# Outputs of the second sequence behind the next pair's scores, and even B blocks copied out of their bank by ACT, in the scan of a two-layer network

## The chip, the cores and the metric

The kernel runs on one core of one Trainium2 chip. The metric is the device time of one execution in microseconds; the kernel before takes 1132.34 us, the median of 3 runs (1130.03 to 1136.43). TensorE (PE) multiplies matrices into eight PSUM banks, VectorE (DVE), ScalarE (ACT) and GpSimd (POOL) work on tiles in SBUF, and the first two of these also read the banks; SyncE (SP) starts DMAs. The engines run apart and wait for one another by semaphores.

## The reference

Eight sequences of 256 tokens with 256 features go through two layers, each a mixer and a feed-forward part, with layer norms and residual sums around them: a state space mixer with a gated feed-forward, a small mixture with low-rank experts, attention, and a mixture of 64 experts. The change is in the state space mixer. Cut to what matters:

```
zxbcdt = u @ in_proj_w.T                       # z, x, B, C, dt
xBC = causal_conv1d(xBC, conv_w, conv_b)       # 4 taps along the sequence, per channel
cb = einsum('bcihn,bcjhn->bcijh', Cr, Br)      # scores, chunks of 128, 32 heads of 64 states
scores = where(mask, exp(cum_i - cum_j) * cb, 0)
y = einsum('bcijh,bcjhp->bcihp', scores, xr) + (part from earlier chunks)
y = (y + D * x) * silu(z + z_bias) @ out_proj_w.T
```

## The kernel before

Four rounds handle two sequences (512 tokens) each. In a round the scan comes first, in each round some 88 us long, then the other stages; the next round's first projections are made in the stages at the round's end.

The scan takes the 32 heads in 16 pairs, p = 0 to 15. A pair has a B block and a C block, each 128 channels by 512 tokens (two sequences of 256). TensorE projects B of every pair into bank 0 and C into bank 1 (`project_bc`, by way of `linear`, L957), two pairs ahead of their use. So the projection of pair p+1 into a bank waits until the block of pair p has been read out of it ("drained"); this wait is `plan.before` in `linear`.

The convolution is shared out. For each block ACT makes the first tap with the bias (`first_tap`, L1487) into the tile `bc` (part of `hf`). Then there are three cases:

- C of pairs 2 to 14: ACT also makes the product of the last tap (`tap_product`, L1496, into `yg`); DVE adds two taps out of the bank (L1825 and L1839), the second of which drains the bank; POOL adds ACT's product (L1714).
- B of odd pairs 3 to 13: the same, with `b_tap_product` (L1504, into `nmax`) and POOL's sum L1707.
- B of even pairs: DVE adds all three taps out of the bank (L1825), and the third drains it.

DVE starts C's taps only when ACT's product is there (`tap3`), and those of an odd B only with `b_tap3`.

A step g is one pair and one sequence, in the order (p, b = 0), (p, b = 1). For each step SP brings two rows of running sums, broadcast to all partitions, into one of four row tiles (`hf`, `dec`, `tmp`, `x`), as soon as the row tile's decays four steps earlier are done; POOL masks the rows (L1693 for b = 0, L1697 with `late_keys` for b = 1); ACT makes the decays from them (`decay`, L1542 and L1544, four instructions a step); TensorE makes the scores of the step (L1124, `states_times_queries`, 16 matmuls of 64 by 64 tiles); DVE multiplies scores and decays (L2085) into one of four tiles `sc`; TensorE adds the outputs (`add_y`, L1141 and L1144, 16 instructions for one sequence of two pairs).

The order of each engine is written out by hand. TensorE, for each pair p up to 13: wait for pair p's blocks; scores of both steps; projection of pair p+2, B then C; and if p is odd, the outputs of pairs p-1 and p, both sequences. ACT, for each step g: the decays of step g+1, then the first tap of pair p+2 (B at b = 0, C at b = 1), then the product if there is one. DVE, for each step: at even g the taps of C; the product of scores and decays; at odd g the taps of B of pair p+2. At step 20 DVE also makes the output of the first half of the channels (L2046, L2053).

Of the kernel before, what the change touches and what calls it, by code (L numbers as in the profile page):

```python
# [5 lines left out]
ALU = mybir.AluOpType  # L6
# [103 lines left out]
def sandwich(nc, A, out):  # L110
    with ExitStack() as ctx:
# [14 lines left out]
        def signal(name, per):  # L126
            return Signal(sem(name), per)
# [96 lines left out]
        sg = xc  # L224

        shared_taps = list(range(3, PAIRS - 1, 2))
        first_product = nmax[:, :, :, :].rearrange("p a i q -> p (a i q)").rearrange("p (b l) -> p b l", b=SEQS)[:, :, TAPS - 1:SEQ]
        last_product = yg[:, 1, :].rearrange("p (b l) -> p b l", b=SEQS)[:, :, TAPS - 1:SEQ]

# [186 lines left out]
        conv_sum = signal("conv_sum", PAIRS - 3)  # L416
        b_tap3 = signal("b_tap3", len(shared_taps))
        b_conv_sum = signal("b_conv_sum", len(shared_taps))
        decayed = signal("decayed", 64)
        masked = signal("masked", 64)  # L420
        y_added = signal("y_added", 64)
# [574 lines left out]
        def _(pe):  # L996
# [81 lines left out]
            for r in range(ROUNDS):  # L1078
# [78 lines left out]
                for p in range(PAIRS):  # L1157
                    for w in range(2):
                        if p < PAIRS - 1:
                            pe.wait_ge(*plan.drained(("BC", p, w), r))  # L1160
                            if w == 1 and p >= 2:
                                pe.wait_ge(conv_sum.sem, conv_sum.at(r, p - 1))
                            if w == 0 and p in shared_taps:
                                pe.wait_ge(b_conv_sum.sem, b_conv_sum.at(r, shared_taps.index(p) + 1))
                    if p + 2 < PAIRS:
                        for b in range(2):
                            states_times_queries(2 * p + b)
                        if p + 2 == PROJ_PAIRS[1]:
                            pe.wait_ge(w_proj[2], 16)
                        for w in range(2):  # L1170
                            project_bc(p + 2, w)
                        if p % 2 == 1:
                            for b in range(2):
                                add_y(p, b)
                    else:
                        b = p - (PAIRS - 2)
                        for i in range(2):
                            g = 2 * (PAIRS - 2) + 2 * b + i
                            if b == 0 and i == 1:
                                for w in range(2):  # L1180
                                    pe.wait_ge(*plan.drained(("BC", PAIRS - 1, w), r))
                            states_times_queries(g)
                            if b == 1 and i == 0:
                                add_y(*steps[g - 1])
                    if p == 0:

                        for c in range(DC):
                            pe.wait_ge(*plan.before(("Y", c), r))
                            pe.matmul(plan[("Y", c)][:, :], zeros_bf[:, :], zeros_wide, start=True,
                                      stop=False, skip_group_check=True).then_inc(plan.fills(("Y", c)), 1)  # L1190
# [242 lines left out]
        def _(act):  # L1433
# [50 lines left out]
            for r in range(ROUNDS):  # L1484
                def first_tap(key, dst, j):
                    act.wait_ge(*plan.full(key, r))
                    act.activation(dst, plan[key][:, :], ACT.Identity, bias=conv_b[:, j:j + 1],  # L1487
                                   scale=conv_w[:, j, TAPS - 1:TAPS]).then_inc(tap0.sem, 1)
# [9 lines left out]
                def b_tap_product(p):  # L1498

                    key, n = ("BC", p, 0), shared_taps.index(p)  # L1500
                    if n > 0:
                        act.wait_ge(b_conv_sum.sem, b_conv_sum.at(r, n))
                    x = plan[key][:, :].rearrange("p (b l) -> p b l", b=SEQS)[:, :, 0:SEQ - TAPS + 1]
                    act.activation(first_product, x, ACT.Copy, scale=conv_w[:, 2 + p, 0:1]).then_inc(b_tap3.sem, 1)  # L1504

                for c in range(DC):
                    first_tap(("X", c), xc[:, c, :], c)
# [40 lines left out]
                for g in range(2 * PAIRS):  # L1548
                    p, b = steps[g]
                    if g + 1 < 2 * PAIRS:  # L1550
                        decay(g + 1)
                    if p + 2 < PAIRS:
                        first_tap(("BC", p + 2, b), bc[:, (p + 2) % 3, b, :], 2 + 16 * b + p + 2)
                        if b == 0 and p + 2 in shared_taps:
                            b_tap_product(p + 2)
                        if b == 1 and p + 2 < PAIRS - 1:
                            tap_product(p + 2)
# [186 lines left out]
        def _(dve):  # L1744
# [89 lines left out]
            def tap_and_drain(r, s, key, dst, j):  # L1834
# [4 lines left out]
                dve.scalar_tensor_tensor(d, x, conv_w[:, j, TAPS - 1 - s:TAPS - s], d, ALU.mult, ALU.add)\  # L1839
                    .then_inc(plan.drains(key), 1)  # L1840

            last_tap = [0]

            def sum_dt(r):
# [118 lines left out]
            for r in range(ROUNDS):  # L1963
# [92 lines left out]
                def all_taps(p, w):  # L2056
                    if w == 1 and p < PAIRS - 1:
                        dve.wait_ge(tap3.sem, tap3.at(r, p - 1))
                        tap(r, 1, [bc_chunk(p, w)], taps_done)
                        tap_and_drain(r, 2, *bc_chunk(p, w))  # L2060
                        return
                    if w == 0 and p in shared_taps:
                        dve.wait_ge(b_tap3.sem, b_tap3.at(r, shared_taps.index(p) + 1))
# [370 lines left out]
```

## Time and profile before

| | |
|---|---|
| median of the runs | 1132.34 us (1130.03 to 1136.43) |
| profiled execution | 1130.17 us |
| its span, first to last instruction | 1128.4 us |
| PE, PEld busy | 1005.3 us (89%), 614.2 us (54%) |
| DVE, ACT, POOL busy | 789.1 (70%), 544.6 (48%), 388.2 us (34%) |
| mean granted TensorE clock | 0.971 of full speed |

The profiled execution is 1.8 us longer than its span and 2.2 us under the median of the runs. PE is TensorE's matmuls and PEld its weight loads, which overlap. Busy shares are means over stages with different limits, and a matmul's end is modelled; what a change in the scan is worth is read from the scan, from what each engine waits for there. "Idle before" and "<-" in a row name the time that the engine waited and what ended the wait.

### The profile page before, as it was taken

How to read it: one execution, taken by the hardware profiler on the slowest of the kernel's cores; microseconds unless marked ns; L12 is line 12 of the kernel's file. 1: busy time of each engine (PE TensorE's matmuls, PEld its weight loads, DVE VectorE, ACT ScalarE, POOL GpSimd, SP SyncE). 2: the span in 40 equal slices, each digit the busy share in tenths (PEclk: the TensorE clock that was granted, in tenths of full speed). 3: DMA queues.
4: the chain of work that ended last, by engine and by line, in shares of the span. 5: the costliest groups of instructions: out<-in, count | busy, mean ns of one | idle time of the engine just before them, and what ended most of it. 6: DMA issues, size and time to landing. Idle time of an engine off the chain costs nothing.

```text
span 1128.4 us, 21206 instructions
## 1 busy us (share of the span) xinstructions
PE 1005.3 (89%) x7808; PEld 614.2 (54%) x7808; DVE 789.1 (70%) x1763; ACT 544.6 (48%) x1154; POOL 388.2 (34%) x601
## 2 busy tenths in 40 slices
PE   6899797899998998989998998988998998979666
PEld 3445545654454666654454666654555666647442
DVE  4888635678889655678888646678888536675435
ACT  3888521346887321446887221446887211431312
POOL 3567201132666011142665011132674101131652
PEclk9999999899999999999999999999999999988978
DMA  6899300003444000003433000004445504005557
GB/s 213 312 297 297 109 1 19 1 2 99 148 133 130 1 1 19 20 2 123 139 133 117 1 1 19 20 2 132 134 140 169 142 1 112 20 1 150 161 213 297
DMA packets 74743, 113.64 MB, mean 101 GB/s; under 512 B 6167, under 2 KB 64670, under 8 KB 73744
## 3 DMA queue, kind: packets, MB, share of 16 engines
q1 hardware_dynamic: 71952, 104.48, 29.0%
q0 software_dynamic: 1536, 3.60, 1.0%
q10 hardware_dynamic: 1152, 4.19, 0.9%
q8 instruction: 63, 1.03, 0.4%
q14 instruction: 40, 0.33, 0.1%
HBM read 93.46 MB, written 19.40 MB: 100 GB/s over the span
## 4 chain that ended last, share of the span: by engine, by line
PE 53%; DVE 21%; ACT 11%; issue 8%; POOL 5%; DMA 1%; SPq 0%; DVEq 0%; POOLq 0%; ACTq 0%
PE bank L957 19%; DVE hf L1825 8%; PE bank L1033 5%; DVE turned_p L2085 4%; PE bank L1238 3%; PE bank L1280 3%; ACT hf L1487 2%; PE bank L1324 2%; PE bank L1327 2%; PE bank L970 2%; ACT dec L1542 2%; POOL rs L1651 2%; PE bank L1379 1%; PE bank L948 1%; ACT nmax L1504 1%
## 5 line engine op out<-in xcount | busy, mean ns | idle before, releaser
L957 PE MATMUL bank<-uT,w_in 128*128 128x512 f32 (+1 forms) x584 | 272.1, 607 | 15.7 <-DVE hf L1825 13.0
L1825 DVE SCALAR_TENSOR_TENSOR hf<-bank,conv_w,hf 128x510 f32<-128x510 f32 (+2 forms) x232 | 169.5, 744 | 35.9 <-ACT yg L1496 27.7
L957 PEld LDWEIGHTS bank<-uT,w_in 128*128 128x128 f32 (+1 forms) x584 | 102.5, 188 | 133.9 <-issue 87.4
L1651 POOL TENSOR_TENSOR rs<-ve,half 128x2 f32<-128x2 f32 x56 | 38.9, 695 | 294.5 <-DVE ve L1969 294.5
L1487 ACT ACTIVATE hf<-bank,conv_b,conv_w 128x512 f32<-128x512 f32 x128 | 98.7, 771 | 62.4 <-PE bank L957 62.4
L1124 PE MATMUL bank<-hf 64*64 64x128 f32 (+3 forms) x2048 | 89.9, 307 | 13.9 <-issue 8.0
L1124 PEld LDWEIGHTS bank<-hf 64*64 64x64 f32 x2048 | 75.1, 135 | 44.4 <-issue 29.9
L957 PE MATMUL bank<-uT,w_gu 128*128 128x512 f32 x224 | 99.0, 593 | 0.0
L1465 ACT ACTIVATE xc<-bank 128x512 f32<-128x512 f32 x44 | 26.3, 597 | 114.0 <-PE bank L957 77.1
L2266 DVE TENSOR_REDUCE nmax<-bank 128x2 f32<-128x256 f32 (+1 forms) x128 | 65.4, 553 | 20.3 <-PE bank L1327 18.1
L1714 POOL TENSOR_TENSOR hf<-hf,yg 128x506 f32<-128x506 f32 x52 | 65.9, 1267 | 25.3 <-DVE hf L1839 21.4
L957 PEld LDWEIGHTS bank<-uT,w_gu 128*128 128x128 f32 x224 | 42.4, 190 | 46.6 <-issue 45.9
L2085 DVE TENSOR_TENSOR turned_p<-dec,bank 128x768 f32<-128x768 f32 x64 | 58.6, 947 | 5.8 <-ACT dec L1544 5.0
L1441 ACT ACTIVATE uT<-bank 128x512 f32<-128x512 f32 x16 | 9.6, 597 | 106.8 <-PE bank L948 106.8
L1033 PE MATMUL bank<-uT_moe,w_sgu 128*128 128x256 f32 x256 | 60.1, 391 | 0.0
L2112 DVE TENSOR_TENSOR hf<-xc,bank 128x512 f32<-128x512 f32 x32 | 22.0, 687 | 54.3 <-PE bank L957 38.2
L1238 PE MATMUL bank<-w_dn,hf 128*128 128x256 f32 x256 | 56.2, 380 | 3.6 <-issue 3.6
L1839 DVE SCALAR_TENSOR_TENSOR hf<-bank,conv_w,hf 128x508 f32<-128x508 f32 x76 | 56.8, 747 | 2.7
L1033 PEld LDWEIGHTS bank<-uT_moe,w_sgu 128*128 128x128 f32 x256 | 50.3, 197 | 12.3 <-issue 5.7
L1697 POOL TENSOR_TENSOR x<-x,late_keys 128x256 f32<-128x256 f32 x64 | 46.7, 751 | 27.2 <-DMA x<-cum_dram 27.0
L1238 PEld LDWEIGHTS bank<-w_dn,hf 128*128 128x128 f32 x256 | 48.4, 190 | 13.1 <-issue 6.8
L1697 POOL TENSOR_TENSOR dec<-dec,late_keys 128x256 f32<-128x256 f32 x56 | 39.8, 732 | 33.6 <-DMA dec<-cum_dram 33.6
(343 smaller groups left out, 2121.1 us busy)
## 6 DMA issues: line engine op xcount, KB each, us to landing
hf<-cum_dram SPq DMA_DIRECT2D x32, 384.0 KB, 3.6
dec<-cum_dram SPq DMA_DIRECT2D x32, 384.0 KB, 3.6
tmp<-cum_dram SPq DMA_DIRECT2D x32, 384.0 KB, 3.6
x<-cum_dram SPq DMA_DIRECT2D x32, 384.0 KB, 3.5
y_dram<-xf SPq DMA_DIRECT2D x16, 512.0 KB, 6.0
w_in<-in_w_in SPq DMA_DIRECT2D x1, 3584.0 KB, 11.4
w_in<-in_w_egu SPq DMA_DIRECT2D x6, 512.0 KB, 9.3
w_in<-y_dram ACTq DMA_DIRECT2D x5, 512.0 KB, 10.6
```

What stands on the lines that cost most here:

```text
L957: mm = pe.matmul(plan[key][0:n, :], w[:, k, cols], uT[:, k, :], start=k == 0, stop=k == DC - 1)
L1033: mm = pe.matmul(plan.of(key, d)[:, i * HALF:(i + 1) * HALF], w_sgu[:, k, o + i * P:o + (i + 1) * P], uT_moe[:, k, j * HALF:(j + 1) * HALF ...
L1124: return pe.matmul(cb[keys, e, first:(SEQ, TRI)[j // 2]], B[:, o + j * KEYS:o + (j + 1) * KEYS], C[:, o + j * KEYS:o + SEQ], start=True, s ...
L1238: mm = pe.matmul(plan[("F", j)][:, i * D:(i + 1) * D], hf[:, f, t * P:(t + 1) * P], w_dn[:, f, :], start=f == 0, stop=f == FF // P - 1)
L1487: act.activation(dst, plan[key][:, :], ACT.Identity, bias=conv_b[:, j:j + 1], scale=conv_w[:, j, TAPS - 1:TAPS]).then_inc(tap0.sem, 1)
L1651: pool.tensor_tensor(rs[:, cols], ve[:, cols], half[:, cols], ALU.pow).then_inc(rstd_ready.sem, 1)
L1697: pool.tensor_tensor(diagonal, diagonal, late_keys[:, :].unsqueeze(1).broadcast_to([P, 2, P]), ALU.add).then_inc(masked.sem, 1)
L1714: pool.tensor_tensor(x, x, last_product, ALU.add).then_inc(conv_sum.sem, 1)
L1825: ins = dve.scalar_tensor_tensor(d, x, conv_w[:, j, TAPS - 1 - s:TAPS - s], d, ALU.mult, ALU.add)
L1839: dve.scalar_tensor_tensor(d, x, conv_w[:, j, TAPS - 1 - s:TAPS - s], d, ALU.mult, ALU.add)\
L2085: dve.tensor_tensor(sc[g % 4], dec[:, d:d + 2, :], both_cb[g % 2][:, :, 0:TRI], ALU.mult).then_inc(plan.drains(("CB", p, b)), 1)
L2266: ins = dve.tensor_reduce(nmax[:, n // 4 % 2, i, col:col + 33:32], S[:, :, cols], AX.X, ALU.max, negate=True)
```

## The change

Two parts, both in the scan.

TensorE: for odd p, the outputs of the second sequence (`add_y(p, 1)`) no longer follow those of the first; they come in the next pair's turn, after its scores and ahead of its projection. For p = 13, the last odd pair with a projection, both stay together.

B of even pairs 2 to 14: behind its first tap ACT copies the whole block from the bank into the tile `nmax` (`copy_raw`), and this copy now drains bank 0. DVE makes the three taps from the copy (`taps_from_raw`), and a new signal, `raw_taps`, tells that they are done. The tile is the one that holds the products of the odd B, so the copy waits for POOL's sum of the odd pair before, and the product of an odd B waits for `raw_taps`. TensorE's scores of an even pair wait for `raw_taps` as well.

```diff
 # TensorE, loop over pairs
+                            if w == 0 and p in raw_pairs:
+                                pe.wait_ge(raw_taps.sem, raw_taps.at(r, raw_pairs.index(p) + 1))
...
+                        if p % 2 == 0 and p > 0:
+                            add_y(p - 1, 1)
                         for w in range(2):
                             project_bc(p + 2, w)
                         if p % 2 == 1:
-                            for b in range(2):
-                                add_y(p, b)
+                            add_y(p, 0)
+                        if p == PAIRS - 3:
+                            add_y(p, 1)
 # ACT
                 def b_tap_product(p):
                     key, n = ("BC", p, 0), shared_taps.index(p)
-                    if n > 0:
-                        act.wait_ge(b_conv_sum.sem, b_conv_sum.at(r, n))
+                    act.wait_ge(raw_taps.sem, raw_taps.at(r, raw_pairs.index(p - 1) + 1))
...
+                def copy_raw(p):
+                    key, n = ("BC", p, 0), raw_pairs.index(p)
+                    if n > 0:
+                        act.wait_ge(b_conv_sum.sem, b_conv_sum.at(r, n))
+                    act.activation(raw_b, plan[key][:, :], ACT.Copy).then_inc(plan.drains(key), 1)
...
                         first_tap(("BC", p + 2, b), bc[:, (p + 2) % 3, b, :], 2 + 16 * b + p + 2)
+                        if b == 0 and p + 2 in raw_pairs:
+                            copy_raw(p + 2)
 # DVE
+            def taps_from_raw(r, p):
+                dst, j = bc[:, p % 3, 0, :], 2 + p
+                raw = raw_b.rearrange("p (b l) -> p b l", b=SEQS)
+                dve.wait_ge(*plan.drained(("BC", p, 0), r))
+                for s in range(1, TAPS):
+                    d = dst.rearrange("p (b l) -> p b l", b=SEQS)[:, :, s:SEQ]
+                    ins = dve.scalar_tensor_tensor(d, raw[:, :, 0:SEQ - s], conv_w[:, j, TAPS - 1 - s:TAPS - s], d,
+                                                   ALU.mult, ALU.add)
...
+                        ins.then_inc(raw_taps.sem, 1)
...
+                    if w == 0 and p in raw_pairs:
+                        taps_done[0] += 1
+                        taps_from_raw(r, p)
+                        return
```

ACT's order in the kernel before, from the first tap of an even B (bank0 into `hf`) to the product of the C of the same pair (bank1 into `yg`); `dec<-tmp` are decays of one step:

```order
L1487 ACTIVATE hf<-bank0,conv_b,conv_w 128x512
L1542 ACTIVATE dec<-tmp,cum_tok 128x256
L1544 ACTIVATE dec<-tmp,cum_tok 128x128
L1542 ACTIVATE dec<-tmp,cum_tok 128x256
L1544 ACTIVATE dec<-tmp,cum_tok 128x128
L1487 ACTIVATE hf<-bank1,conv_b,conv_w 128x512
L1496 ACTIVATE yg<-bank1,conv_w 128x2x253
```

The same place in the changed kernel (its lines are numbered anew, L1495 is `first_tap`, L1518 the copy):

```order
L1495 ACTIVATE hf<-bank0,conv_b,conv_w 128x512
L1518 ACTIVATE nmax<-bank0 128x512
L1556 ACTIVATE dec<-tmp,cum_tok 128x256
L1558 ACTIVATE dec<-tmp,cum_tok 128x128
L1556 ACTIVATE dec<-tmp,cum_tok 128x256
L1558 ACTIVATE dec<-tmp,cum_tok 128x128
L1495 ACTIVATE hf<-bank1,conv_b,conv_w 128x512
L1504 ACTIVATE yg<-bank1,conv_w 128x2x253
```

One instruction has come in, between B's first tap and everything that ACT does for the same pair's C.

TensorE's order before, from the outputs of the first sequence (`turned_p` and `u` are the two tiles `sc` of b = 0, `h1` is the second of b = 1) to the scores of the next, even pair's first step (bank2_3):

```order
L1141 MATMUL bank6_7<-turned_p,x_pad 32x256 x2
L1141 MATMUL bank6_7<-u,x_pad 32x256 x2
L1144 MATMUL bank6_7<-turned_p,x_pad 32x128 x2
L1144 MATMUL bank6_7<-u,x_pad 32x128 x2
L1141 MATMUL bank6_7<-turned_p,x_pad 32x256 x2
L1141 MATMUL bank6_7<-h1,x_pad 32x256 x2
L1144 MATMUL bank6_7<-turned_p,x_pad 32x128 x2
L1144 MATMUL bank6_7<-h1,x_pad 32x128 x2
L1124 MATMUL bank2_3<-hf 64x256 x2
```

In the changed kernel, from the last scores of the even pair (bank4_5, L1127) to its projection (L960, bank0 is B and bank1 is C); the outputs are L1144 and L1147:

```order
L1127 MATMUL bank4_5<-hf 64x256 x2
L1127 MATMUL bank4_5<-hf 64x192 x2
L1127 MATMUL bank4_5<-hf 64x64 x2
L1127 MATMUL bank4_5<-hf 64x128 x2
L1144 MATMUL bank6_7<-turned_p,x_pad 32x256 x2
L1144 MATMUL bank6_7<-h1,x_pad 32x256 x2
L1147 MATMUL bank6_7<-turned_p,x_pad 32x128 x2
L1147 MATMUL bank6_7<-h1,x_pad 32x128 x2
L960 MATMUL bank0<-uT,w_in 128x512 x2
L960 MATMUL bank1<-uT,w_in 128x512 x2
```

The second sequence's four rows have moved from ahead of the even pair's scores to behind them, ahead of the even pair's projection.

## Rows read from the trace of the kernel before

**Rows 1.** The page, costliest groups: projections and taps; busy, mean, idle before, releaser.
```profile
L957 PE MATMUL bank<-uT,w_in 128*128 128x512 f32 (+1 forms) x584 | 272.1, 607 | 15.7 <-DVE hf L1825 13.0
...
L1825 DVE SCALAR_TENSOR_TENSOR hf<-bank,conv_w,hf 128x510 f32<-128x510 f32 (+2 forms) x232 | 169.5, 744 | 35.9 <-ACT yg L1496 27.7
```

**Rows 2.** Chain of waits from 309 to 321 us: start, length, what.
```profile
309.22 2.00 PE bank L957 x4
...
320.85 0.70 PE bank L957
```

**Rows 3.** TensorE in order of time: start, length, line, out<-in, count, idle before.
```profile
302.77 1.32 PE L1124 MATMUL bank<-hf 64*64 64x256 f32 x32
304.02 3.70 PE L957 MATMUL bank<-uT,w_in 128*128 128x512 f32 x8
307.65 1.32 PE L1124 MATMUL bank<-hf 64*64 64x256 f32 x32
309.22 3.81 PE L957 MATMUL bank<-uT,w_in 128*128 128x512 f32 x8 [0.25 <-DVE hf L1825]
312.97 0.41 PE L1141 MATMUL bank<-turned_p,x_pad 128*32 128x256 f32 x2
...
314.40 1.32 PE L1124 MATMUL bank<-hf 64*64 64x256 f32 x32
```

**Rows 4.** Weight loads of TensorE, in order of time, around the C projection.
```profile
311.05 0.30 PEld L957 LDWEIGHTS bank<-uT,w_in 128*128 128x128 f32 x2 [0.67 <-DVE hf L1839]
```

**Rows 5.** ACT in order of time, the same stretch.
```profile
304.58 0.40 ACT L1544 ACTIVATE dec<-dec,cum_tok 128x128 f32<-128x128 f32 x1
306.04 0.78 ACT L1487 ACTIVATE hf<-bank,conv_b,conv_w 128x512 f32<-128x512 f32 x1 [1.07 <-PE bank L957]
306.72 0.50 ACT L1542 ACTIVATE dec<-tmp,cum_tok 128x256 f32<-128x256 f32 x1
...
308.10 0.76 ACT L1487 ACTIVATE hf<-bank,conv_b,conv_w 128x512 f32<-128x512 f32 x1
308.77 0.67 ACT L1496 ACTIVATE yg<-bank,conv_w 128x506 f32<-128x506 f32 x1
```

**Rows 6.** DVE in order of time, the same stretch.
```profile
306.85 2.31 DVE L1825 SCALAR_TENSOR_TENSOR hf<-bank,conv_w,hf 128x510 f32<-128x510 f32 x3
309.47 0.75 DVE L1825 SCALAR_TENSOR_TENSOR hf<-bank,conv_w,hf 128x510 f32<-128x510 f32 x1 [0.30 <-ACT yg L1496]
310.25 0.75 DVE L1839 SCALAR_TENSOR_TENSOR hf<-bank,conv_w,hf 128x508 f32<-128x508 f32 x1
```

**Rows 7.** Groups by line and shape, whole span: busy us, mean ns, idle before.
```profile
L1441 ACT ACTIVATE uT<-bank 128x512 f32<-128x512 f32 x16 | 9.6, 597 | 106.8 <-PE bank L948 106.8
...
L2009 DVE SCALAR_TENSOR_TENSOR x<-h,rs,xin 128x256 f32<-128x256 f32 x16 | 7.0, 482 | 6.5 <-POOL rs L1651 6.5
...
L2197 DVE SCALAR_TENSOR_TENSOR x<-bank,rs,x 128x256 f32<-128x256 f32 x16 | 7.0, 480 | 6.5 <-POOL rs L1651 6.5
...
L2053 DVE TENSOR_TENSOR yg<-yg,sz 128x512 f32<-128x512 f32 x4 | 5.4, 1358 | 0.1
...
L2053 DVE TENSOR_TENSOR yg<-yg,sz 128x256 f32<-128x256 f32 x8 | 3.4, 426 | 0.3
```

**Rows 8.** GpSimd in order of time, beside DVE's product of line 2053.
```profile
338.83 1.87 POOL L1697 TENSOR_TENSOR x<-x,late_keys 128x256 f32<-128x256 f32 x2
```

**Rows 9.** GpSimd in order of time, in the stretch of rows 3.
```profile
308.94 1.41 POOL L1697 TENSOR_TENSOR dec<-dec,late_keys 128x256 f32<-128x256 f32 x2 [1.63 <-DMA dec<-cum_dram]
```

**Rows 10.** TensorE at the end of round 1's scan: sixteen output matmuls, then scores.
```profile
366.41 0.64 PE L1141 MATMUL bank<-turned_p,x_pad 128*32 128x256 f32 x8 [0.29 <-DVE turned_p L2085]
...
367.19 0.87 PE L1124 MATMUL bank<-hf 64*64 64x256 f32 x16
```

**Rows 11.** TensorE at the projection of pair 13 in round 1.
```profile
344.87 3.70 PE L957 MATMUL bank<-uT,w_in 128*128 128x512 f32 x8 [0.71 <-DVE hf L1825]
```

**Rows 12.** Who waited for whom, TensorE in round 0's scan: us, times, longest.
```profile
PE bank L1124 <- DVE hf L1825: 1.7, 1, 1.7
```

More of the change, by code:

```diff
@@ L226, in sandwich @@
         shared_taps = list(range(3, PAIRS - 1, 2))
+        raw_pairs = list(range(2, PAIRS - 1, 2))
+        raw_b = nmax[:, :, :, :].rearrange("p a i q -> p (a i q)")
         first_product = nmax[:, :, :, :].rearrange("p a i q -> p (a i q)").rearrange("p (b l) -> p b l", b=SEQS)[:, :, TAPS - 1:SEQ]
@@ L418, in sandwich @@
         b_conv_sum = signal("b_conv_sum", len(shared_taps))
+        raw_taps = signal("raw_taps", len(raw_pairs))
         decayed = signal("decayed", 64)
@@ L1500, in b_tap_product @@
                     key, n = ("BC", p, 0), shared_taps.index(p)
+                    act.wait_ge(raw_taps.sem, raw_taps.at(r, raw_pairs.index(p - 1) + 1))
+                    x = plan[key][:, :].rearrange("p (b l) -> p b l", b=SEQS)[:, :, 0:SEQ - TAPS + 1]
+                    act.activation(first_product, x, ACT.Copy, scale=conv_w[:, 2 + p, 0:1]).then_inc(b_tap3.sem, 1)
+                def copy_raw(p):
+                    key, n = ("BC", p, 0), raw_pairs.index(p)
                     if n > 0:
                         act.wait_ge(b_conv_sum.sem, b_conv_sum.at(r, n))
-                    x = plan[key][:, :].rearrange("p (b l) -> p b l", b=SEQS)[:, :, 0:SEQ - TAPS + 1]
-                    act.activation(first_product, x, ACT.Copy, scale=conv_w[:, 2 + p, 0:1]).then_inc(b_tap3.sem, 1)
+                    act.activation(raw_b, plan[key][:, :], ACT.Copy).then_inc(plan.drains(key), 1)
                 for c in range(DC):
@@ L1840, in tap_and_drain @@
                     .then_inc(plan.drains(key), 1)
+            def taps_from_raw(r, p):
[6 more added lines that the diff above has]
+                                                   ALU.mult, ALU.add)
+                    if s < TAPS - 1:
+                        link(ins)
+                    else:
+                        ins.then_inc(raw_taps.sem, 1)
             last_tap = [0]
```

## The prediction

> **What bounds the kernel now.** I read the page's costliest groups first, then the chain of waits, then the instructions of each engine through one repeat of the scan in round 1.
>
> The page says where the prize lies: the projections of line 957 leave TensorE idle for 15.7 us, and 13.0 of these end on a tap of line 1825 [rows 1]. The same tap group waits 27.7 us on the ACT product of line 1496 [rows 1]; so the taps themselves mostly wait for ACT. The scan repeats every two pairs. In the chain of waits the repeat runs from the projection of an odd pair (pair 7, 309.22) to that of the next odd pair (pair 9, 320.85): 11.63 us [rows 2]. It closes through the three taps of the even pair's B block, because bank 0 comes free with the third.
>
> On TensorE the scores of pair 5 start at 307.65 and the projection of pair 7 only at 309.22, after an idle 0.25 us [rows 3]. Scores hand over to a projection after 1.25 us when nothing waits (302.77 to 304.02, [rows 3]), so the wait costs 0.31. That is what the change goes for. But there is a second wait 1.83 us later: the C half of the projection loads its weights at 311.05, released by line 1839 [rows 4]. That is the second tap of C of pair 6, which frees bank 1. The reader must see that this wait has its own chain. ACT waits for TensorE until 306.04 and then runs without a break: first tap of B6, four decays, first tap of C6 at 308.10, product of C6 at 308.77, done at 309.43 [rows 5]. DVE has finished B6's three taps (306.85 plus 2.31) at 309.16, idles 0.30 for that product, starts C6 at 309.47 and frees bank 1 at 311.00 [rows 6]. From 311.05 TensorE has no further wait until B8 is full. So the repeat is closed twice, with nearly equal lengths: through B6's taps on DVE, and through B6, decays and C6 on ACT.
>
> **The change part by part.**
>
> *Copy of B by ACT.* It sits exactly in the second chain, between the first tap of B6 and the decays. A plain copy of this shape takes 597 ns [rows 7]; ACT overlaps about 0.10 of an instruction with the next (306.04 plus 0.78 against 306.72, [rows 5]), so it moves what follows by 0.49. Bounds: 0.49 and 0.68, the first tap's own spacing; I take 0.49, the nearest shape and function. ACT's idle 1.07 us does not hide it: that lies before B6 is full, not behind it. The product of C6 is then done at 309.92, C6's taps start at 309.96, and bank 1 is free at 311.49 instead of 311.00. The projection of B7 may start 0.31 earlier, at 308.91, is through at 310.62, and C7 stands and waits for 0.9 us. What comes behind is later by **0.49 per repeat**; the 0.31 is given back entirely, since the scores, outputs and the next B are queued behind C7 on TensorE.
>
> *Taps from the copy.* The count stays three. A tap from SBUF costs what one from PSUM costs: 482 against 480 ns for the same operation with both sources [rows 7]. They start when the copy is done, 306.72 + 0.60 + 0.03 = 307.35 instead of 306.85, and end at 309.66, 0.30 before C6 can start. So up to 0.30 of further delay on DVE is free.
>
> *Contention with GpSimd.* The new taps read two SBUF tensors, the old ones one. The trace has one such instruction beside GpSimd in the scan: the product of line 2053 takes 1358 ns in full width and 426 in half width [rows 7], at least 0.5 more than twice the half; the add on GpSimd that it meets takes 1.87 a pair [rows 8], where a pair alone takes 1.41 [rows 9]. By this row each meeting costs both sides about 0.5. The Trainium skill says the same on its page "SBUF — State Buffer", section "Who interferes with whom": a VectorE instruction with two SBUF inputs and a GpSimd instruction that reads SBUF exclude each other for whole instructions. The trace agrees with that (1358 against 426 ns); without such a rule the term here would be nothing.
> Does a meeting take place? The pair of late-key adds starts at 308.94, when its row has landed [rows 9]; the DMA is started by the decays that end at 304.98 [rows 5]. These come a whole repeat before the next B in ACT's order, so a repeat longer by 0.6 brings the adds 0.6 earlier against the taps: about 308.3, in the middle of taps at 307.35 to 309.66. Bounds per repeat: nothing (the adds land behind the taps, or within the 0.30) and 1.1 (both adds, 1.41, ahead of a tap, less 0.30). I take two meetings of 0.3 each, since the adds can use the pauses between taps, less the 0.30: **0.30**. GpSimd's own delay meets no one: the mask made there is used a repeat's half later.
>
> *Outputs of the second sequence moved.* They go from behind the first half of the outputs to behind the next scores, in six places a round. Work is the same. A group of 32 takes 1.43 (312.97 to 314.40, [rows 3]); 16 take 0.78 with their hand-over (366.41 to 367.19, [rows 10]), so two groups 1.57: **0.14 more** per repeat. Bounds 0.09 and 0.25, for hand-overs not seen. They stay ahead of the next B projection, so the repeat's path is not shortened; the scores and their products start 0.65 earlier, where DVE is not late anyway.
>
> *New waits.* On ACT the product of B7 waits for the taps of B6, since both use one tile; these end at 309.66, and B7 is not full before 310.6. The copy of B8 waits for GpSimd's sum of B7, which belongs to the other half of the repeat; behind it stand the decays and C8, so any delay there would add to the 0.49. TensorE's scores of pair 6 wait for its taps, 309.66, and come after 313. None of the three is late; I count nothing.
>
> Sum of a repeat: 0.49 + 0.14 + 0.30 = 0.93. A round has seven odd pairs from 3 to 15, six repeats. Five count in full: 4.65. The fifth repeat holds the output of the first half on DVE and is long already: it ends at 344.87 after a wait of 0.71 [rows 11], 12.39 us after 320.85 + 11.63. The new length of 12.56 costs 0.2 there. At the first odd pair a wait on B goes and one on C comes: nothing. A round: 4.85; rounds 1 to 3: 14.6. In round 0 rows land late, beside the weights: two repeats have waits of other origin (1.7 once, [rows 12]) that take up about 0.5 each, and the adds come behind the taps: 5 times 0.63 less 1.0, 2.2. Together 16.8. The profiled execution took 1130.2, the median of the runs shown is 1132.3; 1147.0 and 1149.1. I say **1148**.
>
> **Rivals.**
> *No meeting with GpSimd.* The adds land behind or between the taps; what speaks for it is the slack of 0.30 and landing times that vary. Repeat 0.63, round 3.2: 11.8 in all, 1143.
> *GpSimd's adds hold the taps for their whole length.* With both adds (1.41, [rows 9]) ahead of a tap the repeat grows by 0.49 + 0.14 + 1.1 = 1.73, a round by 9, three rounds and round 0 by 29: 1160. For it: DVE's 1358 ns and GpSimd's 1.87 us both look like one waiting for the other's end [rows 7, 8]. Against it: it needs both adds ahead of taps in every repeat, and a longer repeat moves the adds on, out of the taps. The page named above ("SBUF — State Buffer" of the Trainium skill, the same section) would have it so wherever an add comes first.
> *The wait on B is the bound and the copy is hidden.* Then the 13.0 us of [rows 1] go, and the reloads behind C (0.11 a repeat, 2.6), less 24 splits at 0.14 (3.4): 12 faster, 1120. For it: the chain of waits names B's taps in each repeat, and ACT idles 1.07 per repeat. Against: DVE waits for ACT's product of C6, not ACT for DVE. It decides if the product of C6 were done more than 0.49 before DVE wants it; the trace has it 0.30 late.
> *No change.* The copy's delay of C is made up, as 0.31 at B and the earlier scores, with only the splits left: within 5 us of before. Needs a path from the scores to C7 that the rows don't show.
>
> **How the numbers follow.** A measurement of this kernel can tell about 0.5%, 5.7 us, from no change. Forecast (12 to 21 us slower) 0.47; no meeting 0.25; the lock 0.13; no change 0.09; faster 0.06. The first three are all slower; with a little of the second falling under 5.7 us: slower 0.83, same 0.11, faster 0.06. The range must leave out 0.2: 1138 (no meeting, and half of the term of the copy given back) to 1159 (the lock nearly in full).
>
> **What would show it.** In the profile after: line 957 waits for line 1839 or its like (C) where it waited for 1825 (B), about 0.9 to 1.2 each, some six to seven a round; ACT's 128x512 copy at 597 ns directly behind the first tap of even B; its decays 0.49 later against that tap; a repeat of 12.3 to 12.6. Taps that read the copy with a mean above 0.75, or the adds of line 1697 above 0.75, show the meeting. Were the wait on C no longer than 0.2 us, the second chain would not be one, and the forecast falls with it.

## The result, and the profile after

The changed kernel takes 1147.42 us (median of 4 runs, 1142.97 to 1149.45) against 1132.47 beside it (4 runs): a ratio of 1.013, 95% interval 1.0108 to 1.0152. It is 15 us slower; the forecast was 1148. Its profiled execution took 1148.3 with a span of 1146.5, 18.1 longer than before. The four scans, each from the matmul of zeros that opens the outputs to the first output projection, hold 14.9 of the 18.1 (345.6 before, 360.5 after). The other 3.2 lie in the stretches between, which the change doesn't touch; their sum is 782.8 before and 786.0 after, and 781.0 to 787.3 over the profiles below, whatever the edit.

The end of a scan, from the start of its last projection matmul to the first output projection, takes 8.4 us in both kernels where TensorE's clock granted in its last 5.4 us is 1.00 (2.4 GHz), and 9.4 to 9.6 where the mean is 0.68, in part the lower level (1.2 GHz). Both profiles have it low in rounds 2 and 3 and full in rounds 0 and 1, so the 14.9 is free of it; the experiments below have it low in one to three rounds. What lowers it is open: before the change TensorE idles 1.99 us ahead of scores near the end of round 1 (364.44), where the clock stays, and of round 2 (615.76), where it falls.

The page of the kernel after, costliest groups, columns as in [rows 1]:

```profile
L960 PE MATMUL bank<-uT,w_in 128*128 128x512 f32 (+1 forms) x584 | 277.2, 609 | 25.7 <-DVE hf L1855 23.2
...
L1865 DVE SCALAR_TENSOR_TENSOR hf<-nmax,conv_w,hf 128x510 f32<-128x510 f32 (+2 forms) x84 | 73.5, 875 | 25.0 <-ACT nmax L1518 23.1
...
L1713 POOL TENSOR_TENSOR dec<-dec,late_keys 128x256 f32<-128x256 f32 x56 | 49.5, 903 | 22.0 <-DMA dec<-cum_dram 21.9
```

The wait on B of [rows 1] (13.0, on line 1825) has gone; 23.2 us of waiting for line 1855, C's second tap, stand in its place. The taps from the copy (L1865) take 875 ns where taps from a bank take 742, and those of GpSimd's late-key adds that write to `dec`, 732 before, take 903.

TensorE in order of time in round 1, the rows that answer [rows 3]:

```profile
303.32 1.98 PE L960 MATMUL bank<-uT,w_in 128*128 128x512 f32 x4
306.27 1.98 PE L960 MATMUL bank<-uT,w_in 128*128 128x512 f32 x4 [0.97 <-DVE hf L1855]
...
314.64 1.32 PE L1127 MATMUL bank<-hf 64*64 64x256 f32 x32
315.90 1.98 PE L960 MATMUL bank<-uT,w_in 128*128 128x512 f32 x4
318.85 1.98 PE L960 MATMUL bank<-uT,w_in 128*128 128x512 f32 x4 [0.96 <-DVE hf L1855]
...
328.47 1.98 PE L960 MATMUL bank<-uT,w_in 128*128 128x512 f32 x4
```

An odd pair's projection is now in two parts. B starts 1.26 behind the scores (314.64 to 315.90), so nothing waits for bank 0 any more. Four matmuls on, C waits 0.96. From one odd B to the next it is 12.58 and 12.57, where it was 11.63.

ACT, the same stretch, answering [rows 5]:

```profile
313.04 0.78 ACT L1495 ACTIVATE hf<-bank,conv_b,conv_w 128x512 f32<-128x512 f32 x1 [1.75 <-PE bank L960]
313.71 0.59 ACT L1518 ACTIVATE nmax<-bank 128x512 f32<-128x512 f32 x1
314.19 0.51 ACT L1556 ACTIVATE dec<-tmp,cum_tok 128x256 f32<-128x256 f32 x1
...
315.57 0.77 ACT L1495 ACTIVATE hf<-bank,conv_b,conv_w 128x512 f32<-128x512 f32 x1
```

The copy takes 0.59 and the next decay starts 0.48 behind its start. From B's first tap to C's it is 2.53 us, against 306.04 to 308.10, 2.06, in [rows 5]: 0.47 later.

DVE and then GpSimd in the same stretch, one instruction to a row:

```profile
314.33 0.75 DVE L1865 SCALAR_TENSOR_TENSOR hf<-nmax,conv_w,hf 128x510 f32<-128x510 f32 x1 [1.15 <-ACT nmax L1518]
315.12 1.10 DVE L1865 SCALAR_TENSOR_TENSOR hf<-nmax,conv_w,hf 128x508 f32<-128x508 f32 x1
316.25 1.10 DVE L1865 SCALAR_TENSOR_TENSOR hf<-nmax,conv_w,hf 128x506 f32<-128x506 f32 x1
317.27 0.73 DVE L1841 SCALAR_TENSOR_TENSOR hf<-bank,conv_w,hf 128x510 f32<-128x510 f32 x1
```

```profile
314.87 0.80 POOL L1713 TENSOR_TENSOR dec<-dec,late_keys 128x256 f32<-128x256 f32 x1 [0.73 <-DMA dec<-cum_dram]
315.64 1.17 POOL L1713 TENSOR_TENSOR dec<-dec,late_keys 128x256 f32<-128x256 f32 x1
```

The adds start in the first tap. That tap keeps its 0.75; the second and the third take 1.10 each, and the pair of adds takes 1.94 instead of 1.41 [rows 9]. The rows take turns: an instruction that starts while one of the other engine runs ends a fixed time behind that one's end. The first add ends 0.59 behind the first tap (315.67 against 315.08), the second tap 0.55 behind that add (316.22), the second add 0.59 behind that tap (316.81), the third tap 0.54 behind that add (317.35). It is so in the whole run: the 26 taps that start while an add runs end 0.54 to 0.55 behind it, and an add that starts in a tap ends 0.58 to 0.59 behind it, unless its own 0.73 lasts longer. So the later one waits for the end of the earlier; what overlaps is the first 0.2 us of a tap's record (0.75 alone) and the first 0.14 of an add's (0.73 alone).

The three taps take 3.02 together, where three from the bank took 2.31 [rows 6], and the 0.30 that DVE idled ahead of C's first tap in [rows 6] is used up: the row at 317.27 has no wait, and starts 0.08 ahead of the third tap's end.

### The profile page after: what moved, and what is told of

Same layout as the page of the kernel before. It is cut to its first block, busy times and chain, and to the rows that moved or that the text cites. A ratio compares the mean times of both kernels' runs of the same rounds, so it can differ in the third digit from the quotient of the medians.

```text
span 1146.5 us, 21234 instructions
## 1 busy us (share of the span) xinstructions
PE 1014.4 (88%) x7808; PEld 611.9 (53%) x7808; DVE 798.9 (70%) x1763; ACT 557.6 (49%) x1182; POOL 404.8 (35%) x601
## 3 DMA queue, kind: packets, MB, share of 16 engines
q8 instruction: 63, 1.03, 0.4%
## 4 chain that ended last, share of the span: by engine, by line
PE 59%; DVE 18%; issue 9%; ACT 8%; POOL 3%; DMA 2%; SPq 0%; DVEq 0%; POOLq 0%; ACTq 0%
PE bank L960 21%; PE bank L1036 4%; PE bank L1127 3%; PE bank L1288 3%; PE bank L1144 3%; DVE hf L1865 3%; DVE hf L1841 3%; PE bank L1246 2%; PE bank L1332 2%; PE bank L973 2%; PE bank L1335 2%; PE bank L1051 2%; DVE hf L1855 2%; POOL rs L1667 2%; PE bank L951 1%
## 5 line engine op out<-in xcount | busy, mean ns | idle before, releaser
L960 PE MATMUL bank<-uT,w_in 128*128 128x512 f32 (+1 forms) x584 | 277.2, 609 | 25.7 <-DVE hf L1855 23.2
L960 PEld LDWEIGHTS bank<-uT,w_in 128*128 128x128 f32 (+1 forms) x584 | 101.7, 188 | 150.8 <-issue 95.4
L1495 ACT ACTIVATE hf<-bank,conv_b,conv_w 128x512 f32<-128x512 f32 x128 | 98.5, 770 | 59.8 <-PE bank L960 59.8
L1841 DVE SCALAR_TENSOR_TENSOR hf<-bank,conv_w,hf 128x510 f32<-128x510 f32 (+2 forms) x148 | 107.3, 742 | 16.2 <-ACT yg L1504 13.5
L1127 PE MATMUL bank<-hf 64*64 64x128 f32 (+3 forms) x2048 | 89.7, 307 | 12.4 <-issue 8.0
L960 PE MATMUL bank<-uT,w_gu 128*128 128x512 f32 x224 | 99.0, 593 | 0.0
L1127 PEld LDWEIGHTS bank<-hf 64*64 64x64 f32 x2048 | 75.1, 134 | 42.7 <-ACT nmax L1518 18.3
L1865 DVE SCALAR_TENSOR_TENSOR hf<-nmax,conv_w,hf 128x510 f32<-128x510 f32 (+2 forms) x84 | 73.5, 875 | 25.0 <-ACT nmax L1518 23.1
L2300 DVE TENSOR_REDUCE nmax<-bank 128x2 f32<-128x256 f32 (+1 forms) x128 | 65.4, 553 | 20.3 <-PE bank L1335 18.1
L960 PEld LDWEIGHTS bank<-uT,w_gu 128*128 128x128 f32 x224 | 42.3, 190 | 46.6 <-issue 45.9
L1036 PE MATMUL bank<-uT_moe,w_sgu 128*128 128x256 f32 x256 | 57.6, 379 | 0.0
L1713 POOL TENSOR_TENSOR dec<-dec,late_keys 128x256 f32<-128x256 f32 x56 | 49.5, 903 | 22.0 <-DMA dec<-cum_dram 21.9
```

What stands on the lines that cost most here:

```text
L960: mm = pe.matmul(plan[key][0:n, :], w[:, k, cols], uT[:, k, :], start=k == 0, stop=k == DC - 1)
L1036: mm = pe.matmul(plan.of(key, d)[:, i * HALF:(i + 1) * HALF], w_sgu[:, k, o + i * P:o + (i + 1) * P], uT_moe[:, k, j * HALF:(j + 1) * HALF ...
L1127: return pe.matmul(cb[keys, e, first:(SEQ, TRI)[j // 2]], B[:, o + j * KEYS:o + (j + 1) * KEYS], C[:, o + j * KEYS:o + SEQ], start=True, s ...
L1713: pool.tensor_tensor(diagonal, diagonal, late_keys[:, :].unsqueeze(1).broadcast_to([P, 2, P]), ALU.add).then_inc(masked.sem, 1)
L1841: ins = dve.scalar_tensor_tensor(d, x, conv_w[:, j, TAPS - 1 - s:TAPS - s], d, ALU.mult, ALU.add)
L1865: ins = dve.scalar_tensor_tensor(d, raw[:, :, 0:SEQ - s], conv_w[:, j, TAPS - 1 - s:TAPS - s], d, ALU.mult, ALU.add)
```

## The experiments

Each was timed beside the kernel before; the brackets behind a ratio are its 95% interval. "Repeat" is from one odd pair's projection to the next in round 1.

**The split alone.** The kernel before, with the outputs of the second sequence moved and no copy.

```diff
+                        if p % 2 == 0 and p > 0:
+                            add_y(p - 1, 1)
                         for w in range(2):
                             project_bc(p + 2, w)
                         if p % 2 == 1:
-                            for b in range(2):
-                                add_y(p, b)
+                            add_y(p, 0)
+                        if p == PAIRS - 3:
+                            add_y(p, 1)
```

> The kernel before with the outputs of the second sequence moved behind the next pair's scores, and nothing else. My theory (C's chain through ACT closes the repeat as tightly as B's): the two hand-overs more cost 0.14 us a repeat, so the repeat of two pairs goes from 11.63 to 11.77 us in round 1, about 2 to 3 us in all, some 1135, a ratio of 1.002 to 1.003. Rival (the wait on B is the only bound and 0.31 us of it swallow the hand-overs): no change, repeat 11.63.

Measured: 1135.39, ratio 1.0028 [1.0012, 1.0044]. TensorE of this kernel:

```profile
311.48 3.82 PE L957 MATMUL bank<-uT,w_in 128*128 128x512 f32 x8 [0.25 <-DVE hf L1828]
...
323.25 3.81 PE L957 MATMUL bank<-uT,w_in 128*128 128x512 f32 x8 [0.24 <-DVE hf L1828]
```

The repeat is 11.77, 0.14 more than 11.63, and the wait on B is as long as before (0.25, [rows 3]): the moved outputs cost their hand-over and shorten no wait.

**The copy alone.** The changed kernel with the outputs of a pair together, as before (the diff above backwards).

> The changed kernel with the outputs of both sequences left together, as before. My theory: copy and contention make nearly all of the loss, repeat 12.43 us (12.57 less 0.14), about 1144 to 1145, ratio 1.010 to 1.011. Rival (the split makes the loss): near 1132, repeat 11.6.

Measured: 1139.2, ratio 1.0079 [1.006, 1.0099], less than expected. TensorE and DVE of this kernel in round 1, and then its TensorE in round 2:

```profile
312.31 1.98 PE L960 MATMUL bank<-uT,w_in 128*128 128x512 f32 x4
...
324.44 1.99 PE L960 MATMUL bank<-uT,w_in 128*128 128x512 f32 x4
```

```profile
310.75 2.67 DVE L1862 SCALAR_TENSOR_TENSOR hf<-nmax,conv_w,hf 128x510 f32<-128x510 f32 x3 [1.01 <-ACT nmax L1515]
313.37 0.75 DVE L1838 SCALAR_TENSOR_TENSOR hf<-bank,conv_w,hf 128x510 f32<-128x510 f32 x1
```

```profile
567.79 1.98 PE L960 MATMUL bank<-uT,w_in 128*128 128x512 f32 x4
...
580.23 1.98 PE L960 MATMUL bank<-uT,w_in 128*128 128x512 f32 x4
```

In round 1 the repeat is 12.13, the 0.49 of the copy and nothing more, although the adds do meet the taps: three take 2.67. GpSimd in the same stretch, and two steps of the chain of waits:

```profile
311.65 2.35 POOL L1710 TENSOR_TENSOR dec<-dec,late_keys 128x256 f32<-128x256 f32 x2 [0.96 <-DMA dec<-cum_dram]
```

```profile
312.75 0.59 ACT yg L1501
...
313.37 0.76 DVE hf L1838
```

Nothing waits for bank 0 here. The chain of waits runs from the copy (310.13) through the decays, C's first tap (312.08) and its product to C's taps (313.37): it is ACT's side that sets this repeat. Only one tap is longer, since here the adds start at 311.65, in the second of the three. One longer tap (0.35) fits into what DVE has to spare, the idle 0.30 and the 0.08 by which a tap that need not wait starts ahead of the end of the one before. In three repeats of round 2 the adds start in the first tap, two taps are longer, and the repeat is 12.44 to 12.51. The meeting is thus priced in steps: free for one longer tap, 0.3 for two. My expectation had no such step.

**The copy as mere work.** The kernel before, with a copy on ACT that nobody reads; it stands where the change has it, and the taps of an even B still read the bank and start behind it.

```diff
...
+                        if b == 0 and p + 2 in raw_pairs:
+                            copy_raw(p + 2)
```

> The kernel before, with ACT's copy of even B added as a mere load: nobody reads it, the taps still read the bank and drain it, and DVE is let go after the copy instead of after the first tap. My theory: what costs is the 0.49 us on ACT ahead of C; no second SBUF source, so no contention, taps stay at 0.745; repeat 12.12 us, about 10 us in all, 1142, ratio 1.009. C waits no longer than B here. Rival (ACT's idle 1.07 us a repeat hides the copy; the loss comes from the new taps): repeat 11.6 to 11.7, near 1133.

Measured: 1137.18, ratio 1.0064 [1.0046, 1.0082]. TensorE of this kernel:

```profile
311.42 3.82 PE L959 MATMUL bank<-uT,w_in 128*128 128x512 f32 x8 [0.73 <-DVE hf L1838]
...
323.54 3.82 PE L959 MATMUL bank<-uT,w_in 128*128 128x512 f32 x8 [0.73 <-DVE hf L1838]
```

The repeat is 12.12, as expected, and the second to the fourth repeat of all four rounds are as long: 0.49 of ACT work behind B's first tap costs 0.49, with no new taps, no GpSimd and no split. It doesn't tell the two chains apart, though: B's taps start behind the copy here and hold bank 0 as much longer, so the wait on B has grown from 0.25 to 0.73. The copy alone tells them apart. The total is less than expected, 5.8 us for about 10: rounds 1 to 3 have five repeats longer by about 0.5 each, but in round 0 all six together grew by 0.5, beside the two long ones (13.03 and 12.61 before), and the clock at a scan's end was low in one round where it was low in two before, 1.2 us.

**No late-key adds.** The changed kernel with the adds replaced by a fill, which reads nothing; so the masking of late keys is left out.

```diff
-                        pool.tensor_tensor(diagonal, diagonal, late_keys[:, :].unsqueeze(1).broadcast_to([P, 2, P]),
-                                           ALU.add).then_inc(masked.sem, 1)
+                        pool.memset(diagonal, 1e30).then_inc(masked.sem, 1)
```

> The changed kernel with GpSimd's late-key adds replaced by a memset of the same shape, which writes the same places and reads nothing (the second sequence's diagonal blocks get no decay rows this way, its scores there are zero). My theory: the taps from the copy stop meeting the adds and are back at 0.745 us (0.875 in the changed kernel), the repeat falls from 12.57 to 12.27 in rounds 1 to 3, 4 to 5 us less than the changed kernel, about 1143, ratio 1.009. Rival (contention is absorbed, copy and split are all): repeat and time as in the changed kernel, 1147.

Measured: 1140.17, ratio 1.0079 [1.0062, 1.0095]. The page and TensorE of this kernel:

```profile
L1864 DVE SCALAR_TENSOR_TENSOR hf<-nmax,conv_w,hf 128x510 f32<-128x510 f32 (+2 forms) x84 | 63.6, 758 | 24.6 <-ACT nmax L1518 22.6
```

```profile
315.39 1.98 PE L960 MATMUL bank<-uT,w_in 128*128 128x512 f32 x4
...
327.66 1.98 PE L960 MATMUL bank<-uT,w_in 128*128 128x512 f32 x4
```

The taps fall from 875 to 758 ns and the repeat from 12.57 to 12.27, as expected; the time is 3 us under the expected 1143. But this also empties GpSimd's queue, so the next run leaves all its work in.

**The adds held.** The changed kernel, with the adds of an even pair's second step made only when the taps are done.

```diff
                     pool.wait_ge(crow_in[g % CROWS], ...)
+                    if g % 2 == 1 and g // 2 in raw_pairs:
+                        pool.wait_ge(raw_taps.sem, raw_taps.at(r, raw_pairs.index(g // 2) + 1))
```

> The changed kernel with one wait more: GpSimd makes its two late-key adds of an even pair's second step only when the three taps from the copy are done. No work is added or left out; the adds are only moved to where VectorE reads banks. Theory (copy 0.49 + split 0.14 + 0.31 of taps and adds meeting in SBUF): the meeting goes, as it did when the adds were made something else, the repeat of rounds 1 to 3 falls from 12.57 to 12.27, the taps from the copy from 875 to about 760 ns, and the time from 1147 to about 1140 (ratio to before 1.008). Rival 1 (the held adds meet something else, or their decays come late and hold the products): repeat 12.5 or more, 1147 or over. Rival 2 (leaving the adds out shortened GpSimd's queue and that was the gain, not the meeting): repeat 12.57, 1147, though the taps read 760.

Measured: 1142.32, ratio 1.0093 [1.0064, 1.0123], a little over the expected 1140 (its profile has the clock at a scan's end low in three rounds, 1.2 us more than before). Its page, DVE and TensorE:

```profile
L1867 DVE SCALAR_TENSOR_TENSOR hf<-nmax,conv_w,hf 128x510 f32<-128x510 f32 (+2 forms) x84 | 63.4, 755 | 24.6 <-ACT nmax L1518 22.6
...
L1715 POOL TENSOR_TENSOR dec<-dec,late_keys 128x256 f32<-128x256 f32 x56 | 39.8, 730 | 48.5 <-DVE hf L1867 42.8
```

```profile
313.85 2.31 DVE L1867 SCALAR_TENSOR_TENSOR hf<-nmax,conv_w,hf 128x510 f32<-128x510 f32 x3 [1.15 <-ACT nmax L1518]
316.46 0.75 DVE L1843 SCALAR_TENSOR_TENSOR hf<-bank,conv_w,hf 128x510 f32<-128x510 f32 x1 [0.30 <-ACT yg L1504]
```

```profile
315.42 1.98 PE L960 MATMUL bank<-uT,w_in 128*128 128x512 f32 x4
...
327.68 1.98 PE L960 MATMUL bank<-uT,w_in 128*128 128x512 f32 x4
```

The same work in another order: taps at 755, adds at 730, three taps in 2.31, DVE's idle 0.30 back, and the repeat at 12.26. From the first tap to C's it is 2.61 here and 2.94 in the changed kernel; the 0.33 between them is the 0.31 of the repeat. Both rivals (another meeting, and GpSimd's shorter queue as the cause) fall.

**C's tap ahead, without the change.** The kernel before; in steps with a C block ACT makes the first head's decay, then C's first tap and product, then the second head's decay.

```diff
...
+                    late = b == 1 and p + 2 < PAIRS - 1
                     if g + 1 < 2 * PAIRS:
-                        decay(g + 1)
+                        decay(g + 1, (0,) if late else (0, 1))
...
                             tap_product(p + 2)
+                        if late:
+                            decay(g + 1, (1,))
```

> The kernel before, with one order changed on ACT: behind the second step's first decay the first tap and the tap product of C come ahead of the decay of the second head, where both decays stood ahead before. Theory (what stands ahead of C's first tap on ACT is on the path that sets the repeat; C's bank is full about 0.35 us before its first tap starts): the tap starts about 0.35 us earlier, and C's wait of 0.67 us before the matmul shrinks until B's of 0.25 us or the product behind the late decay ends it: repeat 11.4 for 11.63, time 1127 to 1129 (ratio 0.996). Rival (the path is VectorE's, whose products now wait for the late second head): repeat 11.63 or over, ratio 1.000 or more.

Measured: 1127.12 (12 runs), ratio 0.9957 [0.994, 0.9974]: faster than both kernels. ACT, DVE, TensorE and its weight loads:

```profile
307.59 0.78 ACT L1487 ACTIVATE hf<-bank,conv_b,conv_w 128x512 f32<-128x512 f32 x1 [0.97 <-PE bank L957]
...
309.31 0.78 ACT L1487 ACTIVATE hf<-bank,conv_b,conv_w 128x512 f32<-128x512 f32 x1 [0.25 <-PE bank L957]
```

```profile
308.40 3.04 DVE L1828 SCALAR_TENSOR_TENSOR hf<-bank,conv_w,hf 128x510 f32<-128x510 f32 x4 [0.57 <-ACT hf L1487]
```

```profile
310.77 3.70 PE L957 MATMUL bank<-uT,w_in 128*128 128x512 f32 x8 [0.25 <-DVE hf L1828]
...
322.28 3.70 PE L957 MATMUL bank<-uT,w_in 128*128 128x512 f32 x8 [0.24 <-DVE hf L1828]
```

```profile
312.27 0.51 PEld L957 LDWEIGHTS bank<-uT,w_in 128*128 128x128 f32 x2 [0.35 <-DVE hf L1842]
```

C's first tap is 1.72 behind B's, where it was 2.06, and DVE goes from B's three taps into C's first without a pause. The repeat is 11.51; 11.4 was expected. The projection takes 3.70 again where the wait had made it 3.81 [rows 3], and that 0.11 is all there was to gain at C. The wait on B (0.25) stands as before: now it alone bounds the repeat. The four scans of this profile are 3.1 shorter than before; the median fell by 5.7, and where the other 2.6 come from is not shown.

**C's tap ahead, with the change.** The last two edits on the changed kernel.

> The changed kernel with both: the late-key adds held behind the taps from the copy, and C's first tap and tap product ahead of the second head's decay on ACT. Theory (the copy costs 0.49 because it pushes C's first tap, so that taking 0.8 of decay out of its way pays most of it back): repeat 11.8 to 11.9 where 12.27 is expected without it, time 1131 to 1135 (ratio 1.000 to 1.003). Rival (the copy's price is not C's place on ACT but the ACT time itself in the repeat, or the bank of B): repeat 12.2 or more, 1139 or more.

Measured: 1142.01 (1136.67 to 1144.27), ratio 1.0083 [1.005, 1.0116]. TensorE of the profiled execution, which took 1137.6:

```profile
302.62 1.98 PE L960 MATMUL bank<-uT,w_in 128*128 128x512 f32 x4
304.90 1.98 PE L960 MATMUL bank<-uT,w_in 128*128 128x512 f32 x4 [0.29 <-DVE hf L1860]
...
314.52 1.98 PE L960 MATMUL bank<-uT,w_in 128*128 128x512 f32 x4
```

The repeat did what the theory said: 11.90 for 12.26. The time did not: it is 7 to 11 us over the expectation. In the profile round 0 has one repeat of 13.25, and repeats of rounds 2 and 3 spread from 11.89 to 12.28. The four scans are 350.4 us together, 6.0 less than with the adds held (1.1 of it the clock at a scan's end), the stretches between 2.2 more. So a gain in the scans is shown; why most runs lie above the profiled one is open. That they lie apart by 8 us is not special to this edit: the four above 1140 have a mean granted clock of 0.963 to 0.967, the two below 0.968 and 0.973, and the runs of the kernel before beside them go from 1126.76 at 0.974 to 1136.24 at 0.964.

**C's tap ahead, with the copy alone.**

> The copy alone (outputs of a pair together, as before) with C's first tap and tap product ahead of the second head's decay. It tells whether the copy's 0.49 is C's place on ACT. Theory: where no add meets the taps, the repeat falls from 12.12 (copy alone) to 11.7 to 11.8, and where they meet it is 12.0 to 12.1; six repeats and four rounds make 1131 to 1137. Rival (ACT's time or the bank of B is the price, C's place is not): 12.1 without a meeting, 1139 or more.

Measured: 1141.07, ratio 1.0075 [1.0049, 1.0101], over the expected 1131 to 1137. TensorE, ACT and DVE of this kernel:

```profile
303.75 1.98 PE L960 MATMUL bank<-uT,w_in 128*128 128x512 f32 x4
...
316.13 1.98 PE L960 MATMUL bank<-uT,w_in 128*128 128x512 f32 x4
```

```profile
315.78 0.69 ACT L1501 ACTIVATE yg<-bank,conv_w 128x506 f32<-128x506 f32 x1
```

```profile
314.57 2.90 DVE L1865 SCALAR_TENSOR_TENSOR hf<-nmax,conv_w,hf 128x510 f32<-128x510 f32 x3 [1.26 <-ACT nmax L1515]
317.40 0.74 DVE L1841 SCALAR_TENSOR_TENSOR hf<-bank,conv_w,hf 128x510 f32<-128x510 f32 x1
```

ACT has C's product at 316.47 (315.78 plus 0.69), but DVE takes C at 317.40, because the taps from the copy stand ahead of C's in its order and run to then. The shortest repeats of this profile are 11.76 to 11.79, in the range expected without a meeting; most are 12.1 to 12.4. With C's product early DVE has nothing to spare, and each longer tap counts in full. So the copy delays C on two paths: on ACT ahead of C's first tap, and on DVE, whose taps of B start later by it and stand ahead of C's. Easing ACT alone shows the second. The time is over the expectation in part for another reason: the span is 12.3 longer than before, and 4.5 of that lie outside the scans.

## Why the prediction was right

*The copy, 0.49 a repeat:* right. In the changed kernel C's first tap is 0.47 later against B's, and the copy alone, where nothing waits for bank 0, made the repeat 0.50 longer by way of ACT. What carried it was the second chain, read from a wait of 0.67 in the weight loads [rows 4] and DVE's 0.30 [rows 6] at a time when the chain of waits and the page named B alone [rows 1, 2]. The projections' wait for B did go, and C's took its place.

*The split, 0.14:* right to the hundredth (11.77 for 11.63).

*The meeting with GpSimd, 0.30:* right in size, 0.31 by the adds held and 0.30 by the adds replaced. Two taps longer by 0.35 each, less 0.38 to spare (the idle 0.30 and the 0.08 above), is what the rows show. The direction of my reasoning on the place was right too: the adds come earlier against the taps, 0.54 behind their start (314.87 against 314.33) where they were 2.09 behind it (308.94 against 306.85, [rows 6, 9]). But the place that I worked out, 308.3 against 307.35, is 0.95 behind, in the second tap. The copy alone has the adds there (311.65 against 310.75, 0.90), and the term is nothing. So that the term came out is in part luck: the adds came 0.4 earlier than I had them, in the first tap. That I gave the case without a meeting 0.25 was fair; I had no means to place the adds to 0.3 us.

*The row that the 0.5 was read from:* I took the wrong partner. Line 2053's product (338.12, 1.31 long) starts while GpSimd's sum of line 1707 runs (337.61, 1.27 long) and ends 0.55 behind it; the adds of [rows 8] come after and wait for the product. A meeting takes from the later one what is left of the earlier, less the 0.2 or 0.14 that overlap, and not a fixed 0.5.

*The lock for whole instructions (the rival at 1160):* the rule was right, its price wrong. "SBUF — State Buffer" of the Trainium skill, section "Who interferes with whom", has the two kinds of instruction exclude each other and the later one wait for the earlier one's end. The trace agrees: in the changed kernel the later one ends 0.54 to 0.59 behind the earlier. But the rival set both adds ahead of one tap and charged their whole 1.41, less 0.30. Taps and adds take turns, the first tap is ahead of both adds, and each later tap waits for one add, of which part is over: 0.35 a tap. The taps are through at 317.35 and C starts 2.94 behind the first tap, where it was 2.62 [rows 6]: 0.32 a repeat for the rival's 1.1. My own reason for the smaller price, that the adds use the pauses between taps, is not what the rows show.

*The fifth repeat, +0.2:* wrong, it is nothing. TensorE of the changed kernel at the fifth and sixth repeat of round 1:

```profile
344.03 1.98 PE L960 MATMUL bank<-uT,w_in 128*128 128x512 f32 x4 [0.99 <-DVE hf L1855]
...
356.39 1.98 PE L960 MATMUL bank<-uT,w_in 128*128 128x512 f32 x4 [0.61 <-DVE hf L1855]
```

From C to C it is 12.36, as long as before (12.37 from C to C). DVE's output of the first half sets this repeat in both kernels: behind it DVE goes from its products into B's taps without a wait (352.22 in the changed kernel), so the copy is hidden. That the two lengths agree to 0.01 is chance, since B's wait ended the repeat before and C's ends it now. The sixth repeat, without a meeting, grew by 0.71, where I had 0.93.

*The new waits, nothing:* right. From 290 to 370 us TensorE waited for this alone (us, times, longest):

```profile
PE bank L960 <- DVE hf L1855: 6.3, 7, 1.1
```

On ACT the copy (313.71) and the product of the odd B (306.27) follow their first taps (313.04, 305.61) at once.

*The wait on B as the bound (the rival at 1120):* wrong for this kernel. It becomes the bound only where C's tap is moved ahead and the copy is not there.

*The first odd pair, nothing:* nearly. The first odd C starts 5.05 behind the matmul of zeros (288.64 to 293.69) where it was 5.21 before (282.67 to 287.88): 0.15 gained.

```profile
288.64 0.70 PE L1197 MATMUL bank<-zeros_bf 128*128 128x512 bf16 x2
...
293.69 1.98 PE L960 MATMUL bank<-uT,w_in 128*128 128x512 f32 x4 [1.10 <-DVE hf L1855]
```

*The sum.* Scans of rounds 0 to 3 grew by 2.1, 4.5, 4.4 and 4.0, together 14.9; I had 2.2 and three times 4.85, 16.8. The time agrees better than the sum, since I took the middle of two starting values; from the 1132.47 measured beside it, 16.8 more would be 1149.3. The 1.9 too many are mainly, in rounds 1 to 3, the fifth repeat (0.2 a round), the sixth (0.2) and the first pair (0.15 in round 1), and one repeat of 12.26 in round 3; the first repeat, 1.03 to 1.10 longer for 0.93, takes some of it back. In round 0 the sum agreed, in part by luck: no meeting, as said; of the two long repeats before (13.03 and 12.61) nothing is left, which is more than the 1.0 that I took off, and one of 13.14 came that I had not foreseen and whose cause is open.

## What to carry to other kernels

When two waits of a loop are nearly as long, removing the one that the chain names exposes the other, and work put on the other's engine is paid in full: look for the second wait in the weight loads, and for how long the next engine idles ahead of the work that you delay. Ask what else reads the new operand's memory at that time, and which idle time would absorb it; a meeting that fits costs nothing, and a larger one what is left over (here 0.70 less 0.38). Before adding work to shorten a wait, try to reorder what is already there: moving one decay behind C's tap gave 5 us (3 to 7 by its interval), the whole change cost 15.

## What the runs showed of the hardware

- A DVE instruction with two SBUF sources and a GpSimd add (also two SBUF sources) that meet take turns: the later one ends 0.54 us (a tap) or 0.59 (an add) behind the end of the earlier, and the earlier keeps its length. A tap took 1.10 for 0.75, a pair of adds 1.94 for 1.41. A pair of adds can lengthen one tap or two, by where it starts.
- A fill on GpSimd in the same place left the taps at 758 ns. Taps from a bank don't take part: one that starts at 309.47, within an add, takes 0.75 [rows 6, 9], and in the changed kernel adds that start at 310.79, within a tap from the bank (310.72, 0.75 long), take 0.73 each.
- A wait for a bank that ends while the matmuls ahead still run costs TensorE less than its length. Before, the weight loads for C waited 0.67 [rows 4], and the projection was 3.81 for 3.70: 0.11. With C's tap ahead they waited 0.35, and the projection took its 3.70.
